# Moving a sum, two silus, a residual sum and four output copies between the engines of a fused Mamba, attention and mixture-of-experts kernel

**Profiler page.** The page is one execution under the profiler, slowest core; times in us unless marked ns, Lnnn a source line. Parts: engine busy times, 40 slices in busy tenths (PEclk is TensorE's granted clock), DMA queues, the critical chain, the costliest instruction groups (busy, mean ns, idle before and its releaser), DMA issues. The chain is left out here.

```text
span 1783.4 us, 21758 instructions
## 1 busy us (share of the span) xinstructions
PE 1210.5 (68%) x7072; PEld 520.4 (29%) x7072; DVE 1381.3 (77%) x2336; ACT 1089.9 (61%) x1993; POOL 702.1 (39%) x399
## 2 busy tenths in 40 slices
PE   5124577867786678667876787578847864884991
PEld 2002231242224222422233223222323222222871
DVE  4798788988898889888988988798879973401575
ACT  3432767676767677667757776677677844663430
POOL 3364235524561356225622553256324640000354
PEclk8555688978898789878996899689968996895996
DMA  2441634145414641363228231814072405003541
GB/s 68 158 138 28 187 56 158 38 168 102 149 47 141 129 146 41 122 158 123 64 69 210 74 113 42 228 57 138 23 193 84 139 10 111 2 1 94 164 128 51
DMA packets 94021, 185.08 MB, mean 104 GB/s; under 512 B 15512, under 2 KB 48564, under 8 KB 93908
## 3 DMA queue, kind: packets, MB, share of 16 engines
q1 hardware_dynamic: 92500, 180.41, 35.0%
q0 software_dynamic: 1408, 3.29, 0.6%
HBM read 146.47 MB, written 36.86 MB: 103 GB/s over the span
## 5 line engine op out<-in xcount | busy, mean ns | idle before, releaser
L1242 DVE TENSOR_TENSOR_SCAN hst<-dA,PS 128x800 f32<-128x800 f32 x256 | 466.2, 1821 | 36.8 <-ACT dA L924 3.6
L975 ACT ACTIVATE probs<-PS 128x400 f32<-128x400 f32 x800 | 343.6, 526 | 119.5 <-PE PS L1542 119.4
L1542 PE MATMUL PS<-q_stack,k_stack 99*128 99x400 bf16 (+1 forms) x896 | 238.4, 358 | 88.7 <-ACT probs L975 41.7
L924 ACT ACTIVATE dA<-dt_rep,a_sb 128x775 f32<-128x775 f32 x256 | 245.6, 962 | 74.4 <-DVE hst L1242 62.9
L1237 DVE TENSOR_TENSOR PS<-u_rep,b_rep 128x800 f32<-128x800 f32 x256 | 267.5, 1045 | 19.0 <-DMA u_rep<-u_dram 6.5
L965 ACT ACTIVATE probs<-PS 128x400 f32<-128x400 f32 x400 | 201.7, 504 | 120.1 <-PE PS L1509 97.5
L1263 DVE CUSTOM_DVE_ANT_0 probs<-PS,probs 128x400 f32<-128x400 f32 x400 | 219.7, 573 | 42.6 <-PE PS L1514 17.2
L1527 PE MATMUL PS<-probs,v_ext 128*32 128x400 f32 (+1 forms) x1792 | 206.1, 538 | 30.7 <-DVE o_raw L1284 24.1
L1508 PE MATMUL PS<-k_stack,q_stack 96*128 96x400 bf16 (+1 forms) x448 | 142.4, 354 | 96.7 <-DVE k_neg L1258 96.7
L794 POOL TENSOR_TENSOR dt_sb<-hst,c_rep 128x800 f32<-128x800 f32 x72 | 135.8, 1886 | 153.5 <-DVE PS L1237 153.5
L727 POOL TENSOR_TENSOR norm_r<-norm_r,neg_half 100x8 f32<-100x8 f32 x24 | 40.8, 1702 | 390.6 <-DVE norm_r L1030 371.9
(11 more groups left out here) (223 smaller groups left out, 2093.8 us busy)
## 6 DMA issues: line engine op xcount, KB each, us to landing
b_rep<-b_dram SPq DMA_DIRECT2D x64, 400.0 KB, 3.5
c_rep<-c_dram SPq DMA_DIRECT2D x64, 400.0 KB, 3.8
dt_rep<-dt_dram SPq DMA_DIRECT2D x64, 400.0 KB, 6.3
u_rep<-u_dram SPq DMA_DIRECT2D x64, 400.0 KB, 6.3
q_stack<-parts_dram SPq DMA_DIRECT2D x96, 100.0 KB, 4.7
k_stack<-parts_dram SPq DMA_DIRECT2D x96, 100.0 KB, 6.2
dt_dram<-dt_sb SPq DMA_DIRECT2D x16, 400.0 KB, 3.5
u_dram<-sp_l SPq DMA_DIRECT2D x16, 400.0 KB, 3.8
```

The lines of the kernel that those rows point to most:

```text
L924: nc.scalar.activation(dA[:, i % NDA, :].rearrange("p (j t) -> p j t", t=T)[:, :, 1:T], dt_rep[:, gi, :].rearrange("p (j t) -> p j t", t=T ...
L975: nc.scalar.activation(probs[:, j % NPROB, :], bank(4 + j % 3, HALF), ACT.Exp, scale=ATT_SCALE).then_inc(probs_ready.sem, 1)
L1242: nc.vector.tensor_tensor_scan(hst[:, i % 2, :], dA[:, i % NDA, :], dbu, 0.0, ALU.mult, ALU.add).then_inc(scan_done.sem, 1)
L1542: last = nc.tensor.matmul(bank(4 + j % 3, HALF)[strip], k_stack[:, h, kt * P:kt * P + strip.stop - strip.start], q_stack[:, h, q0:q0 + HAL ...
```

**Starting point.**

- time, median of 3 runs: 1782.02 us (1781.24 to 1786.52)
- the profiled execution: 1784.96 us, span 1783.4 us
- VectorE busy: 1381.3 us, 77%
- TensorE busy: 1210.5 us, 68%
- ScalarE busy: 1089.9 us, 61%
- GpSimd busy: 702.1 us, 39%
- mean granted TensorE clock: 0.823 of full speed
- reciprocals L1135 of the turns begin at: 346.91, 531.25, 715.42, 899.94, 1084.02, 1268.23, 1450.11 and 1602.12 us
- chain that ended last, pieces inside the turns: mostly VectorE L1237 and L1242 in the steps

**Task.**

```
x = x + mamba(group_norm(x))          # state-space block, 256 inner channels, 16 states
t = t + relu(attention(ln(t)) @ proj_w + proj_b)     # 8 heads of 16
t = t + moe(ln(t))                    # 2 of 8 experts, the same for a whole sample

# mamba, per sequence of 32 times
xc, z = split(x @ W_in.T);  xc = silu(conv4(xc) + conv_b)
dt_in, B, C = split(xc @ W_xproj.T);  dt = softplus(dt_in @ W_dt.T + b_dt)
h = exp(dt * A) * h + (dt * xc) * B;  y = sum(h * C) + xc * D_skip
out = rms_norm((y * silu(z)) @ W_out.T) * ln_w
```

**Patch.**

- **sum_up(1)** stands between the two convolutions on VectorE and writes to lnT, not xc; the product with z comes after the second convolution. The second x chunk is projected to bank 6 earlier, the attention's output projection goes to bank 4, z's two chunks go one after the other through bank 0.
- **z's silus** stand around the copy of the x-projection on ScalarE, before Abs, Exp and Ln of chunk 0; the squares come after these. TensorE projects z's chunks before and after the second half of the x-projection, and out_project comes after the first dt projection. VectorE does dt and u of chunk 0 before the RMS norm.
- **x_sum** is made in PSUM by TensorE (a second matmul adds x_tok) and copied by ScalarE, after the first decay.
- **The variance** of the next sample's group norm goes from VectorE's front behind the first scan, and its application behind the second.
- **Steps**: LOW_AT 1 to 2, MAX_FROM and MAX_TO 5, 7 to 7, 9, so that the units have 19 steps, 11 to 29. The first negation of keys goes ahead of step MAX_FROM's product. The q stacks are loaded once the q part is stored, the k stacks once the k part is (parts_out is now two signals).
- **The four copies to o_raw** are made by ScalarE, in line with its exponentials.

```diff
-LOW_AT = 1
+LOW_AT = 2
 LN_AT = LOW_AT + 3
...
-MAX_FROM, MAX_TO = 5, 7
+MAX_FROM, MAX_TO = 7, 9
 UNIT_FROM, UNIT_TO = MAX_TO + 2, NSTEP - 2
...
-parts_out = sig("parts_out", 32)
+parts_out = [sig(f"parts_out{i}", 16) for i in range(2)]
 NSTK = 2 * len(Q_PARTS)
...
-                sp.dma_start(parts_dram[i], part[:, :, :]).then_inc(parts_out.sem, 16)
+                sp.dma_start(parts_dram[i], part[:, :, :]).then_inc(parts_out[i].sem, 16)
...
+                sp.wait_ge(parts_out[i].sem, parts_out[i].at(n, 16))
                 for r, a in enumerate(which):
...
-            sp.wait_ge(parts_out.sem, parts_out.at(n, 32))
             load_stacks(0)
...
-                act.wait_ge(y_ready[ck].sem, y_ready[ck].at(m, 1))
+                if ck == 0:
+                    act.wait_ge(y_ready[0].sem, y_ready[0].at(m, 1))
+                else:
+                    act.wait_ge(y_summed.sem, y_summed.at(m, NC_))
             act.wait_ge(conv_done.sem, conv_done.at(f, ck + 1))
...
+            if m is not None:
+                act.wait_ge(y_ready[ck].sem, y_ready[ck].at(m, 1))
             act.wait_ge(xz_up.sem, xz_up.at(f, NC_ + ck + 1))
-            nc.scalar.activation(in_jt(z_act[:, ck, :]), by_tj(wide(2 * ck)), ACT.Silu).then_inc(silu_done.sem, 1)
+            nc.scalar.activation(in_jt(z_act[:, ck, :]), by_tj(wide(0)), ACT.Silu).then_inc(silu_done.sem, 1)
...
-            nc.scalar.activation(oT[:, :], wide(6), ACT.Relu, bias=proj_b_sb[:, 0:1]).then_inc(att_ready.sem, 1)
+            nc.scalar.activation(oT[:, :], wide(4), ACT.Relu, bias=proj_b_sb[:, 0:1]).then_inc(att_ready.sem, 1)
         if f is not None:
...
+            silu_z(0)
+            act.wait_ge(xd_up.sem, xd_up.at(f, 1))
+            nc.scalar.copy(xd[:, :], wide(2)).then_inc(xd_ready.sem, 1)
+            silu_z(1)
+            absolute(0)
+            exp_of(f, 0)
+            ln_of(f, 0)
         if m is not None:
...
-            act.wait_ge(xd_up.sem, xd_up.at(f, 1))
-            nc.scalar.copy(xd[:, :], wide(2)).then_inc(xd_ready.sem, 1)
-            absolute(0)
-            exp_of(f, 0)
-            ln_of(f, 0)
-            silu_z(0)
-            silu_z(1)
             absolute(1)
...
+            if m is not None:
+                decay(f, 0)
+            act.wait_ge(gn_tok_up.sem, gn_tok_up.at(f, 1))
+            if m is not None:
+                act.wait_ge(ln1_var.sem, ln1_var.at(m, 1))
+            nc.scalar.copy(x_sum[:, :, :], tokens(6)).then_inc(xs_ready.sem, 1)
         if m is None and f is not None:
...
-        if f is not None:
+        if m is None and f is not None:
             decay(f, 0)
...
+        def copy_output(acc):
+            if acc == 0:
+                act.wait_ge(f_out.sem, f_out.at(n, 0))
+            act.wait_ge(pv_up.sem, pv_up.at(n, (acc + 1) * (NST - 1)))
+            nc.scalar.copy(o_raw[:, acc // 2, (acc % 2) * HALF:(acc % 2 + 1) * HALF], bank(7, HALF)).then_inc(o_copied.sem, 1)
         for i in range(NSTEP):
...
+                    for acc in range(4):
+                        if j == min((acc + 1) * PER_ACC + 2, NUNIT - 1):
+                            copy_output(acc)
...
-        return nc.vector.scalar_tensor_tensor(xc[:, ck, :], xc[:, ck, :], d_skip_sb[:, ck:ck + 1], wide(0),
+        return nc.vector.scalar_tensor_tensor((xc[:, 0, :], lnT[:, :])[ck], xc[:, ck, :], d_skip_sb[:, ck:ck + 1], wide(0),
                                               ALU.mult, ALU.add)
...
-            src = wide(2 * (1 - ck))
+            src = wide((2, 6)[ck])
             fthen(nc.vector.tensor_scalar(sp_e[:, ck, :], src, conv_w_sb[:, ck, TAPS - 1:TAPS],
...
-            dve.wait_ge(y_summed.sem, y_summed.at(m, NC_))
-            nc.vector.tensor_tensor(in_tj(conv_acc[:, 1, :]), by_jt(xc[:, 1, :]), by_jt(z_act[:, 1, :]),
-                                    ALU.mult).then_inc(y_ready[1].sem, 1)
         if f is not None:
...
+        if m is not None:
+            dve.wait_ge(y_summed.sem, y_summed.at(m, NC_))
+            nc.vector.tensor_tensor(in_tj(conv_acc[:, 1, :]), by_jt(lnT[:, :]), by_jt(z_act[:, 1, :]),
+                                    ALU.mult).then_inc(y_ready[1].sem, 1)
         if n is not None:
...
+        if f is not None:
+            dve.wait_ge(dt_abs.sem, dt_abs.at(f, 1))
+            nc.vector.tensor_scalar(dt_sb[:, 0, :], wide(2), b_dt_sb[:, 0:1], 0.0, ALU.add, ALU.max).then_inc(dt_relu0.sem, 1)
+            low_part(0, fthen)
+            dt_and_u(0)
         if m is not None:
...
-        if f is not None:
-            dve.wait_ge(dt_abs.sem, dt_abs.at(f, 1))
-            nc.vector.tensor_scalar(dt_sb[:, 0, :], wide(2), b_dt_sb[:, 0:1], 0.0, ALU.add, ALU.max).then_inc(dt_relu0.sem, 1)
-        if m is not None:
             dve.wait_ge(normed.sem, normed.at(m, 1))
...
+            dve.wait_ge(xs_ready.sem, xs_ready.at(m, 1))
             tthen(nc.vector.tensor_tensor(t1[:, :, :], x_sum[:, :, :], o_rms, ALU.add))
-        if f is not None:
-            low_part(0, fthen)
-            dt_and_u(0)
-        if m is not None:
             norm_stats(tthen, norm1, t1, 1e-5).then_inc(ln1_var.sem, 1)
-        if f is not None:
-            dve.wait_ge(x_in.sem, x_in.at(f, 16))
-            dve.wait_ge(gn_tok_up.sem, gn_tok_up.at(f, 1))
-            nc.vector.tensor_tensor(x_sum[:, :, :], x_tok[:, :, :], tokens(6), ALU.add).then_inc(xs_ready.sem, 1)
         if m is None and f is not None:
...
-            group_var(f + 1)
         assert n is None or dve_order_p.count == dve_order_p.per_turn, dve_order_p.count
...
+        def negate_keys(half):
+            dve.wait_ge(stacks_in[half].sem, stacks_in[half].at(n, 16 * NSTK))
+            nc.vector.tensor_scalar(k_neg[:, 4 * half:4 * half + 4, :], k_stack[0:KST, 4 * half:4 * half + 4, 0:HALF],
+                                    -1.0, None, ALU.mult).then_inc(k_neg_ready.sem, 1)
         for i in range(NSTEP):
+            if n is not None and i == MAX_FROM:
+                negate_keys(0)
             if m is not None:
...
-                if i == 0:
-                    dve.wait_ge(silu_done.sem, silu_done.at(m, 2 * NC_))
                 if i >= 1:
...
+                group_var(f)
+            if f is not None and i == 1:
                 group_apply(f)
...
-                    if j in (0, PER_ACC - 2):
-                        half = min(j, 1)
-                        dve.wait_ge(stacks_in[half].sem, stacks_in[half].at(n, 16 * NSTK))
-                        nc.vector.tensor_scalar(k_neg[:, 4 * half:4 * half + 4, :], k_stack[0:KST, 4 * half:4 * half + 4, 0:HALF],
-                                                -1.0, None, ALU.mult).then_inc(k_neg_ready.sem, 1)
+                    if j == PER_ACC - 2:
+                        negate_keys(1)
                     dve.wait_ge(relu_ready.sem, relu_ready.at(n, j + 1))
...
-                for acc in range(4):
-                    if (i == UNIT_TO if acc == 3 else (acc + 1) * PER_ACC + 2 in unit_share(i)):
-                        if acc == 0:
-                            dve.wait_ge(f_out.sem, f_out.at(n, 0))
-                        dve.wait_ge(pv_up.sem, pv_up.at(n, (acc + 1) * (NST - 1)))
-                        nc.vector.tensor_copy(o_raw[:, acc // 2, (acc % 2) * HALF:(acc % 2 + 1) * HALF],
-                                              bank(7, HALF)).then_inc(o_copied.sem, 1)
         assert n is None or dve_order_a.count == dve_order_a.per_turn, dve_order_a.count
...
+        if f is not None:
+            if m is not None:
+                pe.wait_ge(xs_ready.sem, xs_ready.at(m, 1))
+            project_in(6, 1).then_inc(xz_up.sem, 1)
+        if n is not None:
             channel_major(o_tok_v, 4).then_inc(oT_up.sem, 1)
-        if n is not None:
             pe.wait_ge(oT_ready.sem, oT_ready.at(n, 1))
-            over_spans(6, proj_w_sb[:, :], oT).then_inc(proj_up.sem, 1)
+            over_spans(4, proj_w_sb[:, :], oT).then_inc(proj_up.sem, 1)
         if f is not None:
...
-            project_in(0, 1).then_inc(xz_up.sem, 1)
+            project_in(0, 2).then_inc(xz_up.sem, 1)
+            pe.wait_ge(silu_done.sem, silu_done.at(f, 1))
+            x_project(0)
+            pe.wait_ge(conv_done.sem, conv_done.at(f, 2))
         if n is not None:
...
+        if f is not None:
+            pe.wait_ge(silu_done.sem, silu_done.at(f, 2))
+            x_project(1).then_inc(xd_up.sem, 1)
+            pe.wait_ge(silu_done.sem, silu_done.at(f, NC_ + 1))
+            project_in(0, 3).then_inc(xz_up.sem, 1)
+            pe.wait_ge(xd_ready.sem, xd_ready.at(f, 1))
+            over_spans(2, w_dt_sb[DT0:P, 0:P], xd[DT0:P, :]).then_inc(dt_up.sem, 1)
         if m is not None:
...
-            for ck in range(NC_):
-                pe.wait_ge(silu_done.sem, silu_done.at(f, ck + 1))
-                last = x_project(ck)
-            last.then_inc(xd_up.sem, 1)
-            pe.wait_ge(xd_ready.sem, xd_ready.at(f, 1))
-            over_spans(2, w_dt_sb[DT0:P, 0:P], xd[DT0:P, :]).then_inc(dt_up.sem, 1)
```

(10 more changed lines are left out.)

**Outcome.** The kernel now needs 1.4% less time.

Before: 1784.23 us, the median of its runs (1781.24 to 1786.52). After: 1758.65 us (1757.21 to 1762.0). The ratio is 0.986, 95% interval 0.9837 to 0.9884. The profiled execution of after has a span of 1755.5 us against 1783.4, so the two traces differ by 27.9 us where 46.6 were forecast. The gain is clear of noise and small, 1.4%.

| stretch | before | after | difference |
|---|---|---|---|
| start to the first reciprocal (first front, first turn) | 346.91 | 336.41 | -10.5 |
| six full turns | 1103.20 (183.87 each) | 1085.09 (180.85 each) | -18.1 |
| last turn, attention alone | 152.01 | 154.92 | +2.9 |
| the rest (experts) | 181.28 | 179.08 | -2.2 |

The account below looks back on a forecast made before the run. VectorE was taken to bound the turn, with ScalarE nearly as full in the unit pass. Seven passes x (3.8+1.7), seven fronts x 0.8 and 2.5 in the last turn made 46.6 us less than 1784.96: 1738 us, range 1710 to 1768.

Parts of the forecast that it names:

- Front, -0.8 a turn: Front between turns on VectorE: gains and new waits sum to -0.8 us a turn, range -3 to +2.5.
- Maxima, -3.8: Maxima and their key stacks: two waits of VectorE go, -3.8 us a turn, range -4.5 to -1.
- first-tile term: Maxima: early key negation lets TensorE make the first tile behind step 7's scan, -2.1 us a turn.
- key-stack term: Ahead of the maxima: q stack issued earlier, half 0 lands 2.5 us earlier, the 1.7 us wait goes.
- rival B's second half: Stacks land no earlier because all 24 loads share the same DMA engines: +1.7 us in each of 7 turns.
- Rival B's first half: Front: dt_rep lands 3 us later, and norm_apply, q and k behind it: +2.5 us in each of 6 turns.
- Unit pass, -1.7: Attention's exponentials between steps: VectorE saves 4.9 us, then waits about 3.2 for dA behind ScalarE: net -1.7 a turn.
- rival A: Unit pass: VectorE stays the bound, as TensorE keeps its clock and score waits shrink; 22 us less, 1716 us; chance 0.20.
- Last turn, -2.5: Last turn, attention alone: stacks are on the chain, so the earlier q stack gives -2.5 us.
- First front: Front before the first turn: gives up one table load, at most -3 us, taken as nothing.
- rival C: Unit pass: ScalarE and TensorE take strict turns, decays fill no gap; 1786 to 1837 us, middle 1811; chance 0.07.
- Rival B: Front and stacks give back: dt_rep lands later and stacks land no earlier; 1765 us; chance 0.18.

Follow-up runs that it names:

- e2: The changed kernel with the second and third decay ahead of the copy into lnT on ScalarE: 1746.49 us, ratio to before 0.9802.
- e1: The changed kernel with the first negation of keys back behind its step's product and scan: 1768.58 us, ratio to before 0.993.
- e3: The changed kernel with the second half's stack loads issued only after the first half has landed: 1756.19 us, ratio to before 0.9858.
- e12: The changed kernel with decays ahead of lnT's copy, fourth o_raw copy behind the last decay, three unused matmuls half way through the maxima: 1730.93 us, ratio 0.9716.
- e5: The changed kernel with the four copies of o_raw back on VectorE, in their old steps: 1758.29 us, ratio to before 0.9863.
- e6: The changed kernel with old steps, late key negation and VectorE's o_raw copies restored, leaving the new front and two parts semaphores: 1772.46 us, ratio to before 0.9942.
- e11: The changed kernel with the edits of e2 and e9, and the fourth o_raw copy behind the last decay: 1758.55 us, ratio to before 0.9877.
- e7: The changed kernel with six more matmuls, results never read, on TensorE in the last front: 1758.54 us, a single run without a ratio.
- e4: The changed kernel with seven more unused matmuls a turn, four ahead of the first maximum tile, three half way through the maxima: 1741.78 us, ratio to before 0.9777.
- e9: The changed kernel with TensorE's sum of the second round of products moved from step 9 to step 7: 1773.15 us, ratio to before 0.9952.
- e8: The changed kernel with the edits of e2, e4 and e7, and the fourth o_raw copy behind the last decay: 1737.32 us, ratio to before 0.9741.

**Why the prediction was right, and where it was not.**

The sign and the main lines held: VectorE paces the front and the maxima, ScalarE and TensorE the unit pass. The size was 18.7 us too large. The time lies in the stated range, 1710 to 1768 us, but outside the forecast's own, 1726 to 1752, and that it lies no higher is in part luck: 7.2 of the 27.9 us come from the first front, which the sum took as nothing, and 2.2 from the experts. Of the signs that it named, turns of 177.5 us (180.85) and no wait before the key negation (0.5 to 1.7) did not come; the others did, but for sizes.

- **Front, -0.8 a turn: half of it.** The single steps came nearly as worked out: waits of 2.0 and 1.1 us on the dt chain (forecast 1.85 and 1.15), 1.8 on the root (1.75), none on the transposes, the first product 35.9 us after the reciprocal where the forecast's 751.4 means 36.0. The second scan waited 2.0 us, not 1.45. At the k part 0.4 us are left (52.83 against 50.19 and one step of 3.0), 0.3 on the mean of six. e2 took those 2.0 us away by an order on ScalarE.
- **Maxima, -3.8: this is the step that failed; it was -1.3.** The first-tile term was right (e1: 1.9 of 2.1). The key-stack term was 1.7, and the way from k part to negation fell only from 13.75 to 13.0 us (means of six turns), with 0.5 to 1.7 of the wait left. The q stack is issued 2.5 us earlier, but the DMA engines were full, in e3 with the first half alone. Two windows behind the k part's store (length, TensorE's clock, DMA share, GB/s), before and after:

```profile
954.00:960.00 6.00, 0.50 1.06 153
```
```profile
936.00:941.00 5.00, 0.51 1.10 140
```

  That was the outcome of rival B's second half, in part; its reason, all 24 loads sharing the engines, is not it, since 12 alone land no earlier (e3). Rival B's first half, dt_rep 3 us later, did not come: the first scan waits for nothing. The larger part is a term that was not in the sum. Moving the maxima by two steps took the first round's sum out of the gap between their halves, and TensorE's clock fell there from 1.00 to 0.50. Products 7 to 9 take 40.14 us on the mean in after. The same work in before, products 5 to 7 (42.8) less the negation (0.5) and the two waits (1.6 and 2.1), is about 38.5, and e12 has 38.46: +1.7 us a turn. The prediction named a clock "well under 0.9 in the pass" as what would make it wrong, and it fell in the maxima instead. It had listed the queues that the maxima are moved past, SyncE's and GpSimd's, but not TensorE's own.
- **Unit pass, -1.7: right in size, and its reason only half right.** Product 9 to reciprocal went from 75.8 to 74.4 (means). That ScalarE's side would set it was right, with dA waits late in the pass as forecast (2.7 and 0.3, forecast 3.2). Its 68.5 us behind step 11's start were right too: it is 68.4. (The 65.4 us that it gives a free VectorE are 21 steps and the extras, not the 20 that it writes.) But the copies taken off VectorE hardly counted: e5 puts them back and loses 0.3 us in the turn shown, 0.6 in the pass on the mean. The other 0.8 to 1.1 us go with TensorE's clock: it is at 0.95 in the pass of after, and in most turns of e5, where the earlier trace rows has 0.91. e6, with the old steps and the copies on VectorE, shows what that is worth: its two turns with a clock of 0.93 to 0.94 behind product 9 take 73.8 and 74.0 us there, the four with 0.92 take 76.0 to 76.1, and VectorE's wait for the first copy is 0.8 and 0.9 us instead of 2.1 to 2.3. That is rival A's premise, a TensorE that keeps its clock. It is read from turns that differ by themselves; no edit was made for it, and why the clock is higher in the pass of after stays open.
- **Last turn, -2.5: wrong, it was +2.9.** The stacks landed no earlier (13.7 us behind the k part, before 13.4), and the k part itself came 2.5 us later (42.34 us behind the reciprocal, before 39.84), with the low clock in the last front. Where the clock stayed up there, in e1, e5, e6 and e11, it is 39.6 to 39.8.
- **First front, taken as nothing, at most -3: mis-sized, it was -7.2.** The lost table load is only 1.3 of it. ScalarE in the first front, before and then after:

```profile
41.33 1.28 ACT L854 ACT_TABLE_LOAD   x1
42.62 2.93 ACT L854 ACTIVATE z_act<-PS 128x800 f32<-128x800 f32 x2
47.27 0.93 ACT L858 ACTIVATE sp_e<-PS,b_dt_sb 128x800 f32<-128x800 f32 x1 [1.72 <-PE PS L1377]
...
61.58 0.94 ACT L924 ACTIVATE dA<-dt_rep,a_sb 128x775 f32<-128x775 f32 x1
```
```profile
32.10 1.54 ACT L859 ACTIVATE z_act<-PS 128x800 f32<-128x800 f32 x1 [0.52 <-PE PS L1386]
...
40.65 1.00 ACT L896 COPY x_sum<-PS 100x1024 f32<-100x1024 f32 x1
...
54.02 0.94 ACT L935 ACTIVATE dA<-dt_rep,a_sb 128x775 f32<-128x775 f32 x1
```

  In before z's silus (2.93) and the wait behind them (1.72) stand between the two softplus chains, on the path to the first decay; now they lie in time in which ScalarE waited for the projections. The first decay comes 7.6 us earlier.
- **Rival A** (VectorE stays the bound) and **rival C** (ScalarE and TensorE in strict turns) did not come. **Rival B** had the nearest time for a reason of which a part was right.
- **The table load.** After's load of 1.28 us (34.58) is followed by its exponential at 35.88; this trace, like the earlier trace rows, shows no gap behind it. The drain of about 1.38 us that the Trainium skill, page "ScalarE: Activation LUTs", section "What ACT_TABLE_LOAD costs", adds to each switch is not seen here.

In us a turn, from the starts (means of six): front -0.3, key stacks -0.7, from the negation to the end of the maxima -0.6, unit pass -1.4, together the 3.0 measured. The -0.6 is the first tile (-1.9 by e1, 2.1 by the wait that went) and the slower tiles (+1.7), which leaves a few tenths without a name. The experts' 2.2 us have no cause in the change; that stretch took anything from 176.2 to 181.3 us in these traces.

**What to carry to other kernels.**

When a block is moved along an in-order engine, list what used to stand in each of its pauses, on TensorE too: a pause of 2 us that was filled before and is empty now can cost almost as much again behind it (1.7 us a turn here). Matmuls that compute nothing can fill such a pause, but they have to fit it (e7), and ahead of a burst instead of in its pause they helped in four turns and failed in two (e4). Before work is moved off the busiest engine, follow the end of the stretch back; if another engine's chain ends it, the gain is handed back at the last join, as 2.8 of the copies' 3.1 us were. And before existing work is put into a pause, ask what releases its last operand: if that lies behind the pause, it makes it longer (e9).

**What the runs showed of the hardware.**

- After a wait of 2.1 us, with 13 us of nearly full work at 0.97 and 3 us more ahead of it, TensorE's granted clock was at 0.50 (1.2 GHz) for most of the next 7 us. There a tile of three matmuls came every 1.0 us (21 in 7 us) instead of every 0.64 (33 in 7 us, before). Three matmuls in the pause kept it at 1.00 (2.4 GHz), in all turns of e4, e8 and e12. A wait of 1.97 us in the last front was followed by 0.50 in after and by 1.00 in e1 and e11, one of 2.17 by 1.00 in before, e5 and e6: the length of the wait alone does not decide it. The Trainium skill, page "TensorE: Matmul & The Clock Gate", section "Why this matters for your kernels", advises against idle gaps between bursts of matmuls. These rows agree in kind, at a gap of 2.1 us.
- A matmul of 400 fp32 columns shows as two records of 0.36 us each: six took 4.3 us (e7).
- On ScalarE a copy of 400 elements took 0.49 us, on VectorE 0.57, and the one of 1024 elements 1.0, as estimated.
